# Graph attention and experts on one core: two groups of small copies move from VectorE to ScalarE, register loads change place, and the experts' small loads are waited for apart

## The chip, the core and the metric

The kernel runs on one core of a Trainium2 chip. A core has five engines with instruction queues of their own: TensorE (PE), VectorE (DVE), ScalarE (ACT), GpSimd (POOL) and SyncE (SP), which only issues transfers here. They meet through semaphores. The metric is the device time of one execution in microseconds.

## The reference

One layer of graph attention and one layer of a mixture of experts, each on normalised rows and each added to its input. There are 6250 nodes of 256 values, 100000 edges sorted by their target, plus one self edge per node, 4 heads of 64, 8 experts with a hidden width of 1024, and the best 2 experts for each node.

```python
e = leaky_relu(a_src[src] + a_dst[dst], 0.2)
m = segment_max(e, dst)                      # per target node and head
e = exp(e - m[dst]);  alpha = e / segment_sum(e, dst)[dst]
out = segment_sum(alpha[:, :, None] * h[src], dst) + bias
x = x + out
probs = softmax(ln(x) @ Wr + br); top 2, weights normalised
h = gelu(xe @ W1 + b1);  y = h @ W2 + b2     # xe = xn * ln_g + ln_b, per expert
x = x + sum of weight * y over the two chosen experts
```

## The kernel before

The program is a row of blocks: preparation of the edge lists, a schedule, the table of node rows, **attention** (about 180 to 1309 us), the router, and the **experts** (from about 1460 us to the end).

*Attention.* Target nodes lie in 49 windows of 128. Edges lie in 196 chunks of 512 (`STEP`, as 4 tiles `t` of 128). A step is one chunk met with one window; there are 244 steps, handled in 61 groups of 4 (`HS`, index `j`). Which chunk place and which window a step uses stands in small integer tables in SBUF (`ring_i`, `win_i`), and how many chunks must have come in `await_i`; engines load these numbers into registers and address tiles with them.

POOL gathers each chunk's 4 x 128 table rows (L753) into one of 16 places of `big` (`chunks_in`). A place is used again when VectorE has weighted its rows for the last time (`rows_weighted`). When a chunk has landed, POOL counts up `chunks_ready`.

The work on a group is spread over three periods of one software pipeline. In period k all engines do the marks of group k+2, the maxima and scores of group k+1 and the sums of group k. Each engine runs its part in the order of its `period` function; loops hold six periods, nine times, with some periods written out ahead of and behind them. On VectorE a period is: weight the rows of step 0 (`weight_rows`, `wrow`, L927, a long instruction of 1.2 us); stage the scores of group k+2 (`stage_scores`: copy 4 x 16 values out of the ring into `a_s`, then compute `minus`); weight step 1; `find_maxima` (a chain of small instructions on `cand`, `best`, `highest`, `cur`); the scan of the scores (`scan_scores`, L967); `merge` 0, weight 2, merge 1, weight 3; `take_segments` (`seg`); `find_scores` (`score`); `recall_nodes` of group k+2 (copy 8 numbers per step out of `dm`, the table of the nodes' values and running maxima, into `known`, and 4 of them into `cur`); merge 2, merge 3. `copied` (L155) is the helper that both groups of copies are made with. `link` and `LINKS` count a semaphore that VectorE uses to wait for its own last instruction.

ScalarE's period is: `mark_edges` (16 instructions into `dist`, one into `onehot16`) as soon as `minus` is there; the exponential of `shrink_x`; `widen`; `take_transposed` (2 copies out of `ohT_ps`); the exponential of `score`. TensorE's period is four `add_rows` (L822), and between them the transposes of the scores, `spread_nodes`, the transposes of the running maxima, `transpose_marks` and `collect_maxima`.

*Experts.* There are 56 slots of 256 tokens, each for one expert, in two buffers `b`. TensorE computes the hidden rows of slot q, then transposes the gathered rows of slot q+1 (L1659), then the product `y` of slot q. VectorE does in slot q: split the hidden rows into two parts (`split_hidden`), `take_x` of slot q+1 (scale and shift with the expert's parameters `prm_sb`), `split_weights` of slot q+1 (four long instructions if the buffer's expert is new, otherwise only counting semaphores up), then `take_y` (add `b2_sb`, weight, add what the output holds so far). SyncE loads, per slot, `prm_sb` (6 KB) and `b2_sb` (one row to all 128 partitions, 128 KB), when `y_taken` says that the buffer's slot q-2 is done, and, when the expert is new, the raw weights, after the split of the slot before. One semaphore, `prm_loaded`, counts both small loads, and TensorE waits for it in front of the transposes. An expert lasts about seven slots, so there are seven changes, each with two slots (one per buffer) that split weights.

Of the kernel before, what the change touches and what calls it, by code (L numbers as in the profile page):

```python
# [23 lines left out]
ALU = mybir.AluOpType  # L24
ACT = mybir.ActivationFunctionType
# [8 lines left out]
HS = 4  # L34
# [4 lines left out]
def gat_moe(nc, x, src, dst, gW, att_src, att_dst, gbias, Wr, br, ln_g, ln_b, W1, b1, W2, b2, out):  # L39
# [40 lines left out]
    with ctx:  # L80
# [545 lines left out]
        with ExitStack() as st:  # L626
# [5 lines left out]
            LINKS = 17  # L632
# [16 lines left out]
            known = sb("known", [P, HS, D8])  # L649
            cur = sb("cur", [P, HS, D8])  # L650
# [32 lines left out]
            a_s_staged = sem("a_s_staged")  # L683
            asT_made = sem("asT_made")
# [77 lines left out]
            def _(act):  # L762
                def mark_edges(g, b):
# [136 lines left out]
            def _(dve):  # L900
# [44 lines left out]
                def stage_scores(g, m):  # L945

                    b, r = m % 2, m % 3
                    dve.load(pos_regs[r], ring_i[0:1, bass.ds(HS * g, HS)])
                    need = dve.value_load(await_i[0:1, bass.ds(HS * g + HS - 1, 1)], min_val=1, max_val=CHUNKS)
                    dve.wait_ge(chunks_ready, need)  # L950
                    mine = places(r)
                    for j in range(HS):
                        last = copied(a_s[:, b, :, j, :], chunks_in[:, bass.ds(mine[j], 1), :, ROW:].rearrange("p o t h -> p (o t) h"))
                    last.then_inc(a_s_staged, 1)
# [25 lines left out]
                def recall_nodes(g, m, link):  # L980

                    dve.load(win_regs[m % 3], win_i[0:1, bass.ds(HS * g, HS)])
                    mine = windows(m % 3)
                    for j in range(HS):
                        last = copied(known[:, j, :], dm[:, bass.ds(mine[j], 1), :].rearrange("p o c -> p (o c)"))
                    link(last)
                    link(nc.vector.tensor_copy(cur[:, :, 0:H], known[:, :, 0:H]))  # L987
# [46 lines left out]
                def period(k, m, link):  # L1034
# [5 lines left out]
                    if sums:  # L1040
                        weight_rows(k, 0, held[0])
# [763 lines left out]
```

## Time and profile before

| | |
|---|---|
| three runs | 2256.40, 2258.98 (median), 2259.49 us |
| the profiled execution: its time, and the span of its trace | 2264.81, 2263.1 us |
| granted TensorE clock over the span | 0.869 |
| busy: PE, DVE | 1699.5 us (75%), 1762.0 us (78%) |
| busy: ACT, POOL | 922.8 us (41%), 1176.2 us (52%) |
| attention, 600 to 800 us: busy PE, DVE, ACT, POOL | 159.37, 170.08, 120.31, 136.52 of 200 us |
| experts, 1500 to 1700 us: busy PE, DVE, ACT, POOL | 178.92, 145.73, 48.66, 105.89 of 200 us |

Busy time counts the instructions that an engine itself runs; register, branch, semaphore and DMA-issuing instructions are not in it. The idle time in front of an instruction is put down to what released it; "issue" is time in which it waited for nothing that the profile shows. L12 is line 12 of the kernel. Names are the program's, without buffer numbers, so `cur` stands for `cur`, `cur_r` and `cur16`, `big` for the ring of chunks as well as for the raw weights.

### The profile page before, as it was taken

The page shows a single profiled execution, that of the slowest core. Times are in us where ns is not written, and L with a number is a line of the kernel's source. Part 1 is how long each engine was busy: PE and PEld are TensorE (multiplying, and loading weights), DVE is VectorE, ACT ScalarE, POOL GpSimd, SP SyncE. Part 2 cuts the span into 40 slices and gives each one's busy share as a digit, 9 for nine tenths or more (in the row PEclk, how much of TensorE's full clock was granted, in tenths as well). Part 3 has the DMA queues.
Part 4 walks back from the last instruction along what each step waited for, and adds up shares of the span by engine and source line. Part 5 has one row for each costly group of instructions (what it writes and reads, how often), then busy time and mean ns, then how long its engine had stood idle before and what let it go on. Part 6 is the DMA issues. An engine that isn't in the chain of part 4 may idle for free. (4 is left out here: it accounts for less than half of the span.)

```text
span 2263.1 us, 53804 instructions
## 1 busy us (share of the span) xinstructions
PE 1699.5 (75%) x15576; PEld 1518.5 (67%) x15576; DVE 1762.0 (78%) x5235; ACT 922.8 (41%) x1962; POOL 1176.2 (52%) x1182
## 2 busy tenths in 40 slices
PE   0192787787777878777787857378989889987898
PEld 0071666666666667666666646278989889887898
DVE  8772888888888888888888886777677776777775
ACT  0023665656555656565556525222212222222222
POOL 0126777776666666666666000125454555455554
PEclk9995888988898888887888965589999999999999
DMA  6323444444443444444434051524333342334322
GB/s 150 22 104 103 113 112 113 113 114 100 100 103 98 101 100 103 100 101 99 103 95 104 3 180 60 151 89 125 90 116 106 103 128 77 103 103 133 122 86 49
DMA packets 236460, 230.52 MB, mean 102 GB/s; under 512 B 139946, under 2 KB 195393, under 8 KB 236222
## 3 DMA queue, kind: packets, MB, share of 16 engines
q0 software_dynamic: 53760, 148.33, 23.9%
q1 hardware_dynamic: 143582, 79.21, 12.9%
q10 hardware_dynamic: 38912, 0.50, 1.0%
q8 instruction: 97, 1.59, 0.3%
q14 instruction: 109, 0.89, 0.1%
HBM read 194.80 MB, written 35.79 MB: 102 GB/s over the span
## 5 line engine op out<-in xcount | busy, mean ns | idle before, releaser
L753 POOL DMA_INDIRECT big<-table,edge_src x784 | 741.6, 946 | 328.3 <-issue 230.7
L822 PE MATMUL sum_ps<-wrow,onehot 128*128 128x260 f32 x1952 | 592.5, 456 | 227.0 <-DVE wrow L927 226.9
L822 PEld LDWEIGHTS sum_ps<-wrow,onehot 128*128 128x128 f32 x1952 | 421.8, 227 | 310.0 <-issue 178.7
L768 ACT ACTIVATE dist<-iota_row,minus 128x128 bf16<-128x128 f32 x976 | 291.7, 387 | 370.5 <-DVE minus L958 361.6
L1640 ACT ACTIVATE hid<-hid_ps,prm_sb 128x256 f32<-128x256 f32 x448 | 187.9, 470 | 601.5 <-PE hid_ps L1652 571.9
L927 DVE SCALAR_TENSOR_TENSOR wrow<-weight_ps,big 128x1040 f32<-128x1040 f32 x244 | 300.4, 1232 | 32.2 <-issue 27.2
L1650 PE MATMUL hid_ps<-xe_top,w_top 128*128 128x256 f32 x896 | 258.2, 288 | 39.7 <-DVE w_rest L1561 25.8
L1596 POOL DMA_INDIRECT xin<-xr,from_row x112 | 148.4, 1325 | 262.1 <-POOLq L1082 216.5
L1650 PE MATMUL y_ps<-w_top,hid_top 128*128 128x256 f32 x896 | 262.8, 293 | 2.9 <-DVE hid_rest L1561 2.9
L1651 PE MATMUL y_ps<-w_top,hid_rest 128*128 128x256 f32 x896 | 257.4, 287 | 0.0
L1652 PE MATMUL y_ps<-w_rest,hid_top 128*128 128x256 f32 x896 | 257.2, 287 | 0.0
L1651 PE MATMUL hid_ps<-xe_top,w_rest 128*128 128x256 f32 x896 | 253.4, 283 | 0.0
L1652 PE MATMUL hid_ps<-xe_rest,w_top 128*128 128x256 f32 x896 | 253.2, 283 | 0.0
L941 DVE SCALAR_TENSOR_TENSOR acc<-acc,shrink,sum_ps 128x65 f32 x976 | 207.0, 270 | 33.0 <-DVE cur L987 14.9
L1596 POOL DMA_INDIRECT sofar<-out_x,from_row x112 | 137.0, 1223 | 169.1 <-DMA out_x<-yo,to_row 135.6
L1617 POOL DMA_INDIRECT out_x<-yo,to_row x112 | 117.8, 1052 | 181.8 <-DVE yo L1758 162.7
L1650 PEld LDWEIGHTS hid_ps<-xe_top,w_top 128*128 128x128 f32 x896 | 173.6, 194 | 47.7 <-issue 38.2
L1650 PEld LDWEIGHTS y_ps<-w_top,hid_top 128*128 128x128 f32 x896 | 176.6, 197 | 3.3 <-issue 3.1
L1651 PEld LDWEIGHTS y_ps<-w_top,hid_rest 128*128 128x128 f32 x896 | 176.4, 197 | 0.0
L1652 PEld LDWEIGHTS y_ps<-w_rest,hid_top 128*128 128x128 f32 x896 | 175.5, 196 | 0.0
L1651 PEld LDWEIGHTS hid_ps<-xe_top,w_rest 128*128 128x128 f32 x896 | 173.1, 193 | 0.0
L1652 PEld LDWEIGHTS hid_ps<-xe_rest,w_top 128*128 128x128 f32 x896 | 173.0, 193 | 0.0
(256 smaller groups left out, 2847.4 us busy)
## 6 DMA issues: line engine op xcount, KB each, us to landing
big<-in_L_ffn_W SPq DMA_DIRECT2D x32, 1024.0 KB, 8.1
big<-table,edge_src POOLq DMA_INDIRECT x784
b_sb<-in_L_ffn_b SPq DMA_DIRECT2D x56, 128.0 KB
big<-in_x SPq DMA_DIRECT2D x9, 768.0 KB, 12.3
table<-hx SPq DMA_DIRECT2D x24, 264.0 KB, 2.2
xr<-xn SPq DMA_DIRECT2D x6, 903.0 KB
big<-in_x SPq DMA_DIRECT2D x6, 896.0 KB, 10.3
out_x<-big SPq DMA_DIRECT2D x6, 896.0 KB
```

Of the source, the lines that this page charges most:

```text
L753: pool.indirect_dma_start(chunks_in[:, c % PLACES_IN, t, :], None, table, bass.IndirectOffsetOnAxis(ap=src_all[:, c, t:t + 1].bitcast(U32) ...
L768: last = nc.scalar.activation(dist[:, j, t, :], iota_row[:, :], ACT.Abs, bias=minus[:, b, j, t:t + 1])
L822: last = nc.tensor.matmul(sum_ps[:, j % 2, 0:ROW], onehot[:, b, j, t, :], wrow[:, j, t, :, :].rearrange("p h c -> p (h c)"), start=(t == 0 ...
L927: nc.vector.scalar_tensor_tensor(wrow[:, j, :, :, :], wgt[:, j, :, :].unsqueeze(3).to_broadcast([P, T, H, HD + 1]), 1.0, chunks_in[:, bass ...
L941: last = nc.vector.scalar_tensor_tensor(a, a, shrink[:, b, j, h:h + 1], sum_ps[:, j % 2, cols], ALU.mult, ALU.add)
L1596: pool.indirect_dma_start(tile[:, b, t, :], None, table, bass.IndirectOffsetOnAxis(ap=from_row[:, c:c + 1], axis=0)).then_inc(loaded, 16)
L1617: pool.indirect_dma_start(out, bass.IndirectOffsetOnAxis(ap=to_row[:, c:c + 1], axis=0), yo[:, q % 2, t, :], None, bounds_check=N - 1, oob ...
L1640: nc.scalar.activation(hid[:, (c // 2) % 2, c % 2, :], hid_ps[:, c // 2, (c % 2) * TOK:(c % 2 + 1) * TOK], ACT.Gelu, bias=prm_sb[:, b, c:c ...
L1650: nc.tensor.matmul(out_ap, a_top, b_top, start=first, stop=False)
L1651: nc.tensor.matmul(out_ap, a_rest, b_top, start=False, stop=False)
L1652: return nc.tensor.matmul(out_ap, a_top, b_rest, start=False, stop=last)
```

## The change

In the attention stage, ScalarE makes both groups of small copies: it stages the scores at the start of its period (and there waits for the chunks), and recalls the nodes' rows at its end (after `cur_made`, with a new semaphore `recalled` that `find_maxima` waits for). `known` becomes 12 values wide: the node's value, a slot for the new maximum (so that `cur` is a view of `known` and the copy into it goes), and the old maximum. VectorE keeps `minus`, now ahead of the first weighting of the period, and loads both sets of registers behind the fourth one. In the experts, the parameters are loaded when the buffer's gelu is done, and waited for in `take_x`; b2 has a semaphore of its own, waited for in `take_y`; and `take_y` stands between the two halves of `split_weights`.

```diff
-            known = sb("known", [P, HS, D8])
-            cur = sb("cur", [P, HS, D8])
+            known = sb("known", [P, HS, D8 + H])
+            cur = known[:, :, 0:D8]
+            old_max = known[:, :, D8:]
...
             @block.scalar
             def _(act):
...
+                def stage_scores(g, b):
+
+                    act.load(pos_regs, ring_i[0:1, bass.ds(HS * g, HS)])
+                    need = act.value_load(await_i[0:1, bass.ds(HS * g + HS - 1, 1)], min_val=1, max_val=CHUNKS)
+                    act.wait_ge(chunks_ready, need)
+                    act.sem_inc(chunks_seen, 1)
+                    mine = [act.snap(reg, min_val=0, max_val=PLACES_IN - 1) for reg in pos_regs]
+                    for j in range(HS):
+                        last = nc.scalar.activation(a_s[:, b, :, j, :],
+                                                    chunks_in[:, bass.ds(mine[j], 1), :, ROW:].rearrange("p o t h -> p (o t) h"),
+                                                    ACT.Copy)
+                    last.then_inc(a_s_staged, 1)
+
+                def recall_nodes(g):
+
+                    act.load(win_regs, win_i[0:1, bass.ds(HS * g, HS)])
+                    mine = [act.snap(reg, min_val=0, max_val=NW) for reg in win_regs]
+                    if later(g, 1):
+                        act.wait_ge(cur_made, g)
+                    for j in range(HS):
+                        last = nc.scalar.activation(known[:, j, :].rearrange("p (a h) -> p a h", h=H)[:, 0:3:2, :],
+                                                    dm[:, bass.ds(mine[j], 1), :].rearrange("p o (a h) -> p (o a) h", h=H), ACT.Copy)
+                    last.then_inc(recalled, 1)
...
                     if marks:
+                        stage_scores(k + 2, m % 2)
                         mark_edges(k + 2, m % 2)
...
                         nc.scalar.activation(wgt, score[:, :, :, :], ACT.Exp).then_inc(weights_made, 1)
+                    if marks:
+                        recall_nodes(k + 2)
...
-                def stage_scores(g, m):
+                def load_steps(g, m):
+
+                    dve.load(pos_regs[m % 3], ring_i[0:1, bass.ds(HS * g, HS)])
+                    dve.load(win_regs[m % 3], win_i[0:1, bass.ds(HS * g, HS)])
+
+                def offset_windows(g, m):
...
                     dve.wait_ge(win_made, g + 1)
+                    dve.wait_ge(recalled, g + 1)
...
+                    if marks:
+                        offset_windows(k + 2, (m + 2) % TURN)
                     if sums:
                         weight_rows(k, 0, held[0])
-                    if marks:
-                        stage_scores(k + 2, (m + 2) % TURN)
-                    if sums:
                         weight_rows(k, 1, held[1])
...
                         weight_rows(k, 3, held[3])
                     if marks:
+                        load_steps(k + 2, (m + 2) % TURN)
                         take_segments(k + 2, (m + 2) % RING, link)
                     if maxima:
                         find_scores(k + 1, (m + 1) % 2, link)
-                    if marks:
-                        recall_nodes(k + 2, (m + 2) % TURN, link)
...
                     if not new:
+                        sp.wait_ge(gelu_done, FC * q - FC)
+                    sp.dma_start(prm_sb[:, b, :], prm[bass.ds(mine, 1)].rearrange("o p c -> p (o c)")).then_inc(prm_loaded[b], 16)
+                    if not new:
                         sp.wait_ge(y_taken, q - 1)
...
                 def transpose(q, i, b):
-                    pe.wait_ge(prm_loaded[b], 32 * (i + 1))
                     pe.wait_ge(x_gathered[b], 32 * (i + 1))
...
                     dve.wait_ge(xT_made, q + 1)
+                    dve.wait_ge(prm_loaded[b], 16 * (i + 1))
...
+                        between()
                         dve.wait_ge(w2_loaded[b], 16 * (i + 1))
...
                         if not early:
-                            split_weights(q + 1, i + b, 1 - b, False)
-                    take_y(q, i, b, new)
+                            split_weights(q + 1, i + b, 1 - b, False, between=lambda: take_y(q, i, b, new))
+                    if early or not following:
+                        take_y(q, i, b, new)
```

VectorE around the end of one period and the start of the next, inside the loop, before (ISA and REGISTER_ALU rows are waits and address computations; TENSOR_LOAD loads registers):

```order
L919 ISA
L916 ISA
L927 ISA
L927 SCALAR_TENSOR_TENSOR wrow<-weight_ps,big 128x1040
L948 ISA
L948 TENSOR_LOAD ring_i
L949 ISA
L949 TENSOR_LOAD await_i
L949 ISA x2
L919 ISA
L155 REGISTER_ALU
L155 TENSOR_SCALAR a_s<-big 128x4x4
```

The same place now:

```order
L952 ISA
L949 ISA
L989 ISA
L989 TENSOR_TENSOR minus<-wbase,dst_t 128x16
L960 ISA
L960 SCALAR_TENSOR_TENSOR wrow<-weight_ps,big 128x1040
```

The loads and the `a_s` copies are gone from between the weightings, and `minus` stands ahead of the first. VectorE behind the fourth weighting of a period, now:

```order
L960 ISA
L960 SCALAR_TENSOR_TENSOR wrow<-weight_ps,big 128x1040
L980 REGISTER_ALU
L980 TENSOR_LOAD ring_i
L981 REGISTER_ALU
L981 TENSOR_LOAD win_i
L1002 CAST seg<-ends 128x16
```

Before, `seg` followed the weighting directly, and the load from `win_i` stood behind the scores. ScalarE at the end of a period and the start of the next, inside the loop, before:

```order
L789 REGISTER_ALU
L790 ACTIVATE onehotT<-ohT_ps 128x1024
L809 ACTIVATE weight_ps<-score 128x64
L765 REGISTER_ALU
L768 ACTIVATE dist<-iota_row,minus 128x128 x16
```

The same place now, behind the exponential of `score` (L840), the first of four `known` copies and the first of four `a_s` copies shown (`...` for the others):

```order
L784 TENSOR_LOAD win_i
L785 ISA
L789 ISA
L789 ACTIVATE known<-dm 128x2x4
...
L771 ISA
L771 TENSOR_LOAD ring_i
L772 ISA
L772 TENSOR_LOAD await_i
L772 ISA x2
L775 ISA
L777 REGISTER_ALU
L777 ACTIVATE a_s<-big 128x4x4
```

Between the last exponential and the first `dist` now stand three loads and eight copies; the wait for the chunks is among the ISA rows. Counted with the multiples, ScalarE's loop body has 161 instructions before and 316 now.

## Rows read from the trace of the kernel before

**Rows 1.** Busy time by stretch: us; busy (instructions) per engine; granted clock; DMA share; GB/s.
```profile
180.00:330.00 150.00, 92.22 (x1055) 77.10 (x1056) 100.45 (x394) 85.02 (x174) 113.39 (x121) 0.75 0.44 111
600.00:800.00 200.00, 159.37 (x1734) 131.71 (x1733) 170.08 (x651) 120.31 (x245) 136.52 (x145) 0.87 0.41 103
```

**Rows 2.** Waits, 400 to 1000 us (total, times, longest); the page's group of gathers.
```profile
ACT dist L768 <- DVE minus L958: 185.9, 33, 9.1
...
L753 POOL DMA_INDIRECT big<-table,edge_src x784 | 741.6, 946 | 328.3 <-issue 230.7
```

**Rows 3.** VectorE in order of time: start, us, instruction, [idle before <- releaser].
```profile
805.63 1.24 DVE L927 SCALAR_TENSOR_TENSOR wrow<-weight_ps,big 128x1040 f32<-128x1040 f32 x1 [3.58 <-issue]
...
819.33 0.22 DVE L1032 TENSOR_TENSOR score<-score,edge_bank 128x64 f32<-128x64 f32 x1
820.07 0.56 DVE L155 TENSOR_SCALAR known<-dm 128x8 f32 x4 [0.51 <-issue]
...
821.14 0.29 DVE L941 SCALAR_TENSOR_TENSOR acc<-acc,shrink,sum_ps 128x65 f32 x1 [0.31 <-DVE cur L987]
...
823.42 1.24 DVE L927 SCALAR_TENSOR_TENSOR wrow<-weight_ps,big 128x1040 f32<-128x1040 f32 x1
825.02 0.62 DVE L155 TENSOR_SCALAR a_s<-big 128x16 f32 x4 [0.36 <-issue]
825.67 0.17 DVE L958 TENSOR_TENSOR minus<-wbase,dst_t 128x16 f32<-128x16 int32 x1
825.81 1.24 DVE L927 SCALAR_TENSOR_TENSOR wrow<-weight_ps,big 128x1040 f32<-128x1040 f32 x1
826.97 0.15 DVE L993 TENSOR_SCALAR absent<-win_bank 128x4 f32<-128x4 f32 x1
...
841.05 1.24 DVE L927 SCALAR_TENSOR_TENSOR wrow<-weight_ps,big 128x1040 f32<-128x1040 f32 x1
```

**Rows 4.** POOL in order of time: gathers without a wait, and the last one's start.
```profile
180.37 0.95 POOL L753 DMA_INDIRECT big<-table,edge_src  x1 [0.30 <-issue]
...
289.24 0.95 POOL L753 DMA_INDIRECT big<-table,edge_src  x1 [0.30 <-issue]
...
1242.60 0.95 POOL L753 DMA_INDIRECT big<-table,edge_src  x1 [0.30 <-issue]
```

**Rows 5.** VectorE in order of time: second staging, last scan, last merge of the stage.
```profile
216.10 0.63 DVE L155 TENSOR_SCALAR a_s<-big 128x16 f32 x4 [8.52 <-POOLq L744]
...
1276.09 1.20 DVE L967 TENSOR_TENSOR_SCAN runmax<-resT,first_ps 16x512 f32<-16x512 f32 x1
...
1308.42 0.86 DVE L941 SCALAR_TENSOR_TENSOR acc<-acc,shrink,sum_ps 128x65 f32 x4 [1.06 <-PE sum_ps L822]
```

**Rows 6.** ScalarE in order of time, one period of the attention stage.
```profile
825.88 4.78 ACT L768 ACTIVATE dist<-iota_row,minus 128x128 bf16<-128x128 f32 x16 [5.65 <-DVE minus L958]
...
832.60 0.21 ACT L802 ACTIVATE shrink<-shrink_x 128x16 f32<-128x16 f32 x1
...
835.78 1.94 ACT L790 ACTIVATE onehotT<-ohT_ps 128x1024 bf16<-128x1024 bf16 x2 [1.18 <-PE ohT_ps L863]
837.60 0.24 ACT L809 ACTIVATE weight_ps<-score 128x64 f32<-128x64 f32 x1
```

**Rows 7.** Experts: a wait from 1480 us on; VectorE, then TensorE, around one change of expert.
```profile
PE xeT_ps L1659 <- DMA b_sb<-in_L_ffn_b: 46.6, 26, 4.1
...
1827.76 0.69 DVE L1752 TENSOR_TENSOR yb<-y_ps,b_sb 128x512 f32<-128x512 f32 x1 [1.88 <-PE y_ps L1652]
...
1857.48 1.23 DVE L1558 CAST w_top<-big 128x2048 fp32r<-128x2048 f32 x1 [1.46 <-issue]
...
1878.98 0.69 DVE L1752 TENSOR_TENSOR yb<-y_ps,b_sb 128x512 f32<-128x512 f32 x1 [5.44 <-PE y_ps L1652]
...
1861.28 0.38 PE L1650 MATMUL hid_ps<-xe_top,w_top 128*128 128x256 f32 x1 [1.19 <-DVE w_rest L1561]
...
1869.93 1.12 PE L1659 MATMUL xeT_ps<-ident,xin 128*128 128x128 f32 x4 [2.91 <-DMA b_sb<-in_L_ffn_b]
```

More of the change, by code:

```diff
@@ L631, in gat_moe @@
             TURN = 6
-            LINKS = 17
+            LINKS = 15
             chunks_in = big[:, 0:PLACES_IN * T * TROW].rearrange("p (n t c) -> p n t c", n=PLACES_IN, t=T)
@@ L683, in gat_moe @@
             a_s_staged = sem("a_s_staged")
+            chunks_seen = sem("chunks_seen")
+            recalled = sem("recalled")
             asT_made = sem("asT_made")
@@ L762, in _ @@
             def _(act):
+                win_regs = [act.alloc_register(f"recall_win{j}") for j in range(HS)]
+                pos_regs = [act.alloc_register(f"stage_place{j}") for j in range(HS)]
+                def stage_scores(g, b):
[18 more added lines that the diff above has]
+                    last.then_inc(recalled, 1)
                 def mark_edges(g, b):
@@ L943, in merge @@
                     last.then_inc(merged, 1)
-                def stage_scores(g, m):
+                def load_steps(g, m):
+                    dve.load(pos_regs[m % 3], ring_i[0:1, bass.ds(HS * g, HS)])
+                    dve.load(win_regs[m % 3], win_i[0:1, bass.ds(HS * g, HS)])
+                def offset_windows(g, m):
                     b, r = m % 2, m % 3
[L948 to L954, printed above, removed]
                     dve.wait_ge(edges_loaded[r], 16 * 3 * HS * (g // RING + 1) if isinstance(g, int) else loads_of(g, m))
@@ L978, in take_segments @@
                                             ALU.subtract).then_inc(seg_made, 1)
[L980 to L987, printed above, removed]
                 def find_maxima(g, mine, link):
@@ L1013, in find_maxima @@
                     keep(1)
-                    link(nc.vector.tensor_tensor(best[:, :, :], old[:, :, :], known[:, :, H:].rearrange(by_head), ALU.max))
+                    link(nc.vector.tensor_tensor(best[:, :, :], old[:, :, :], old_max.rearrange(by_head), ALU.max))
                     if later(g, 1):
@@ L1068, in _ @@
                 before_loop = link.count[0]
-                assert before_loop == 6 + (LOOP0 + 1) * LINKS, before_loop
+                assert before_loop == 4 + (LOOP0 + 1) * LINKS, before_loop
                 with dve.Fori(0, LOOPS) as i:
@@ L1511, in gat_moe @@
             prm_loaded = [sem(f"slot_prm_loaded{b}") for b in range(2)]
+            b2_loaded = [sem(f"slot_b2_loaded{b}") for b in range(2)]
             x_gathered = [sem(f"x_gathered{b}") for b in range(2)]
@@ L1719, in take_x, with split_weights @@
                     nc.vector.tensor_reduce(weight[:, b, :], weigh[:, b, :, :], X, ALU.add).then_inc(weigh_made, 1)
-                def split_weights(q, i, b, new):
+                def split_weights(q, i, b, new, between=lambda: None):
                     def fresh():
@@ L1734, in same @@
                         dve.sem_inc(w1_split[b], 2)
+                        between()
                         dve.wait_ge(w2_loaded[b], 16 * (i + 1))
@@ L1751, in take_y @@
                     dve.wait_ge(y_made, q + 1)
+                    dve.wait_ge(b2_loaded[b], 16 * (i + 1))
                     nc.vector.tensor_tensor(yb[:, :, :], y_ps[:, b, :].rearrange("p (t d) -> p t d", t=NT),
```

11 lines of the change are left out of this document (5 added, 6 removed).

## The prediction

> **What bounds the kernel now.** I read the busy times in two stretches first, then who waits for whom, then one period of each engine in order of time, because averages over the whole span mix stages with different limits. In the steady attention stretch the reader is to see VectorE (DVE) busy for 170.1 of 200 us, GpSimd (POOL) for 136.5 and ScalarE (ACT) for 120.3 [rows 1]. Busy shares do not settle which one leads, so the waits come next. ACT stands 185.9 us in 33 periods (5.6 us in each) for `minus`, which VectorE writes. The gathers on POOL have 328.3 us of idle in front of them over the whole stage, 230.7 of them the 0.3 us of issue between two gathers, so about 98 us are waits of another kind, for a place of the ring, which VectorE frees with `wrow` [rows 2]. VectorE itself waits for nobody in the period shown: every gap before its instructions is "issue" or its own previous instruction [rows 3]. So VectorE paces this stage, with a period of 841.05 - 823.42 = 17.63 us, and once in six periods 3.58 us more at the loop's branch [rows 3].
>
> The second limit is POOL. From 180.37 to 289.24 it issues 88 gathers without one wait, 108.87 / 87 = 1.2514 us apart. There are 784 gathers for 61 periods, so 12.85 gathers or 16.08 us in each period. Nothing in the change touches that.
>
> The expert stage is a chain on TensorE; its matmuls wait 46.6 us in all for the broadcast of b2 in front of the transposes, in 26 of the slots [rows 7].
>
> **Attention, part by part: VectorE.** (1) The score staging leaves: between two `wrow` at 823.42 and 825.81 lie 2.39 us; with nothing between them the step is 826.97 - 825.81 = 1.16; `minus` stays and takes 825.81 - 825.67 = 0.14. Saved: 1.09 us. (2) The recall leaves: from the end of the last score instruction (819.33 + 0.22 = 819.55) to the first merge at 821.14, 1.59 us. The merges behind it need sums that TensorE has made by then, at most a few tenths late for the second. (3) The register loads now stand behind the fourth `wrow`. One load of four registers cost 820.07 - 819.33 = 0.74 us in the open [rows 3]; two of them are 1.48, and the cover is 1.16. So they cost between 0 (hidden) and 1.48 (no cover at all); I take 0.2, near the difference. New period: 17.63 - 1.09 - 1.59 + 0.2 = 15.15 us, and with 3.58 / 6 = 0.6 for the branch 15.75. The ends are 15.5 and 17.0.
>
> **ACT.** Its period now is 837.60 + 0.24 - 825.88 = 11.96 us, of which 1.18 is a wait for the transposes: 10.78 of work [rows 6]. Added are eight small copies. The trace shows none on ACT; the nearest rows are the small exponential (0.21) and one of sixteen `dist` steps (4.78 / 16 = 0.30), so 1.7 to 2.4 us. Added are also one load of four registers (0.74 by VectorE's row) and the ring and await loads with their wait, which on VectorE took up to 825.02 - 823.42 = 1.60 us. Sum: 14.8 to 15.5 us, 15.4 to 16.1 with a loop branch like VectorE's. All of it falls into the 5.65 us that ACT now idles [rows 6], and `minus` comes about 2.4 us earlier for it, since it moves ahead of the first `wrow` and out from behind the staging. The added wait is that for the chunks: behind it on ACT stand the marks, the shrink exponential, the widening and the transposed copies, and TensorE's score transposes wait for the staged scores. VectorE needs the recalled rows only at its `absent` step, some 2.4 us after its period starts.
>
> One rule speaks against this part. VectorE's row shows 3.58 us of issue at the loop's return [rows 3]; ACT's loop body grows from 161 to 316 instructions, as the order of the two programs lists them. The Trainium skill, "Runtime: NRT & Kernel Launch", Instruction fetch mechanics, says that instructions are fetched ahead only in sequence, through a window of two blocks of 256, and that a taken branch out of that window stalls. By it the old body could be inside the window and the new one not, so ACT would now pay a return stall in nine iterations; that is the 0.6 already in the sum of ACT above, so the result of the sum is the same, but it brings ACT's upper end to POOL's 16.08 and gives weight to the second rival. That ACT pays it before cannot be told from these rows, as its wait for `minus` covers it.
>
> **What is late next.** 15.75 for VectorE and 15.4 to 16.1 for ACT are below POOL's 16.08, so POOL becomes the pace: ring places come free earlier than it asks for them. Then the stage's end follows from POOL alone. The first gathers start as before; the last of the 784 would start at 180.37 + 782 x 1.2514 = 1159.0 instead of 1242.60 [rows 4]. A group's scores are staged about 3.2 us after its last gather has started (the 28th starts at 180.37 + 26 x 1.2514 = 212.9, the staging at 216.10 [rows 5]), so the last chunk is there at 1162.2. From there: staging about 0.9, transposes and hand-over about 1.1, then what now runs from the last scan at 1276.09 to the stage's last merge at 1308.42 + 0.86, which is 33.2, less one recall (1.6), plus about 0.8 because the marks now start only with the chunk. That is 34.4 and gives 1196.6 against 1309.3: **112.7 us saved**. With VectorE alone it would have been 61 x (17.63 - 15.15) = 151; the difference of 38 is what POOL keeps.
>
> **Experts.** TensorE's wait for b2 goes, since the transposes then wait for the gathered rows only. It is not all gained. The large waits sit in the two slots behind each of the seven changes of expert, where VectorE works without a gap: it splits weights, takes y, splits the hidden rows, and the next split (1857.48) starts when it is through, whatever TensorE did. So in the first of the two slots TensorE gets to the end sooner and then waits longer for w_rest (today 1.19 us at 1861.28). In the second slot, 2.91 us of wait at 1869.93 go, and the slow matmuls behind them with it; about 1 us comes back, because the last pair of hidden rows is split too late for the product [rows 7]. I count half of 46.6, 23 us, and 2 us for the small waits of plain slots: **25 us**. The ends are 0 (VectorE holds all of it) and 47 plus a little for the clock. Taking y ahead of the second half of the split costs nothing: the sum of VectorE's work in between is the same, y is long made there, the w2 parts are wanted about 6 us later, and the next weight load waited for both before too. SP sends the small parameters one slot earlier and b2 at the old time; b2 is wanted only when y is made.
>
> **Sum.** 112.7 + 25 = 138 of the profiled 2264.8 us, which is 5.8 us above the median of the runs shown (2258.98). From the median: 2259 - 138 = 2121 us.
>
> **Rivals.**
> - *Several engines close to 16 us hand delay to each other* (VectorE 15.75, ACT up to 16.1, TensorE busy 159.4 of 200 us [rows 1], each with its branch stall), so that the stage goes at about 16.6 us. For it: the margins are a few tenths, and a group needs three or four new chunks in turn, so POOL's work is uneven. Against it: the ring holds about five chunks of slack. Price: 0.5 x 54 = 27, so 2148 us. Register loads that are not hidden end here too.
> - *The expert stage gives all its b2 wait* and the clock with it: another 22 to 30 us, 2095 us. Against it is VectorE's unbroken work at each change of expert.
> - *TensorE's clock.* It was granted 0.87 of full speed in the steady stretch (2.4 GHz most of the time, 1.2 GHz the rest) and 0.75 in 180 to 330 us, where VectorE still waited for chunks [rows 1]. A stage paced by POOL could look like the latter. The 88 gathers without a wait lie in that same stretch, so the pace was held at 0.75 too; I give this no chance of its own but keep it in the range.
> - *Slower than before:* ACT, at the head of its period, holds the marks until the chunks are in, and its in-order chain of staging, marks, widening, transposed copies, exponential and recall becomes the longest cycle. It decides once ACT's period is over 17.63, which takes 6.9 us for eight copies and three loads instead of 4.0 to 4.7. At 19 us a period the stage is 61 x 1.4 = 85 longer, less 25 in the experts: 2319 us. Only if a copy with an address from a register costs ACT some 0.3 us more than any small row shows.
>
> **How the numbers follow.** My forecast (POOL paces, 2110 to 2135) has 0.58, the second pace 0.24, the larger expert gain 0.12, the slower case 0.04, and 0.02 is left for a change that does next to nothing. The likeliest is 2121. The range for 8 in 10 reaches from the larger gain to a little beyond the second pace: 2095 to 2162. Within 0.2% (4.5 us, about what a measurement of this kernel can tell from no change) lies only the last case: faster 0.95, same 0.01, slower 0.04.
>
> **What would show it.** In the profile after: gathers 1.25 us apart with hardly a wait for `wrow` (a few us instead of some 98); the last gather near 1159; the idle time of ACT before `dist` replaced by a wait for the gathers, before the first staging copy; VectorE's gaps before the scan or the merges instead of none; periods of 15 and 20 us in turn with a mean of 16.1. In the experts, no wait of the transposes for b2, and longer waits for w_rest at the changes. Wrong would be: POOL still waiting for `wrow` (then VectorE, TensorE or ACT paces); a small copy of ACT over 0.35 us; more than 0.6 us of issue behind the fourth `wrow`; an expert stage shortened by under 10 or over 40 us.

## The result, and the profile after

The changed kernel takes 2130.76 us, the median of 4 executions (2128.76 to 2133.56), beside 2258.64 us for the kernel before (4 executions): ratio 0.9436, 95% interval 0.942 to 0.9453, so 127.9 us faster. Forecast were 2121 us in a range of 2095 to 2162.

The profiled execution took 2128.77 us, its span is 2127.0 us, and TensorE was granted 0.887 of full speed in the mean (0.869 before). From 600 to 800 us it was 0.90, with 0.87 before [rows 1], so a lower clock, which the prediction kept in its range, did not come:

```profile
600.00:800.00 200.00, 169.33 (x1919) 142.87 (x1920) 174.63 (x625) 148.71 (x384) 151.27 (x160) 0.90 0.46 114
```

First the page of the kernel after, its groups of gathers and of `dist` (busy and mean ns, then idle before them and its releaser):

```profile
L756 POOL DMA_INDIRECT big<-table,edge_src x784 | 741.9, 946 | 244.9 <-issue 236.1
...
L798 ACT ACTIVATE dist<-iota_row,minus 128x128 bf16<-128x128 f32 x976 | 290.8, 386 | 0.6 <-DVE minus L989 0.5
```

Beside [rows 2] the reader is to see two things. Of the 328.3 us in front of the gathers 244.9 are left, nearly all of them issue, so GpSimd hardly waits any more. Its busy time in the row of 600 to 800 us is still only 151.27 of 200 us, below VectorE's 174.63, since the 0.30 us of issue between two gathers are not in it. ScalarE's wait for `minus` is gone. The waits of the kernel after from 400 to 1000 us (total, times, longest) say where it went:

```profile
POOL big L756 <- issue: 140.5, 457, 0.9
ACT a_s L777 <- POOLq L747: 100.0, 27, 9.6
...
DVE acc L974 <- PE sum_ps L855: 21.2, 35, 1.8
...
POOL big L756 <- DVE wrow L960: 4.6, 15, 0.3
```

ScalarE now waits in front of its first staging copy for the announced chunks, and GpSimd waits 4.6 us for `wrow`. In the same window of the kernel before it was 61.1:

```profile
POOL big L753 <- DVE wrow L927: 61.1, 29, 6.2
```

The gathers stand 1.25 us apart up to the last; GpSimd at the end of its list, in order of time:

```profile
1157.86 0.95 POOL L756 DMA_INDIRECT big<-table,edge_src  x1 [0.30 <-issue]
1159.11 0.95 POOL L756 DMA_INDIRECT big<-table,edge_src  x1 [0.30 <-issue]
```

In [rows 4] the last one starts at 1242.60. VectorE over one period without a wait for chunks on its path, the answer to [rows 3]:

```profile
803.28 2.39 DVE L960 SCALAR_TENSOR_TENSOR wrow<-weight_ps,big 128x1040 f32<-128x1040 f32 x2
...
812.55 1.22 DVE L960 SCALAR_TENSOR_TENSOR wrow<-weight_ps,big 128x1040 f32<-128x1040 f32 x1
813.71 0.18 DVE L1002 CAST seg<-ends 128x16 bf16<-128x16 f32 x1
...
817.94 1.24 DVE L960 SCALAR_TENSOR_TENSOR wrow<-weight_ps,big 128x1040 f32<-128x1040 f32 x1
```

The period is 817.94 - 803.28 = 14.66 us, where it was 17.63. More went with the recall than the prediction took. It read 1.59 us in the period before the one that it measured; in the period of 17.63 us itself the last score instruction and the first merge of the kernel before were these:

```profile
836.94 0.22 DVE L1032 TENSOR_TENSOR score<-score,edge_bank 128x64 f32<-128x64 f32 x1
...
839.10 0.86 DVE L941 SCALAR_TENSOR_TENSOR acc<-acc,shrink,sum_ps 128x65 f32 x4 [0.66 <-DVE cur L987]
```

Between them lie 839.10 - 837.16 = 1.94 us. The two register loads stand between the `wrow` at 812.55 and `seg` at 813.71; the step is 1.16 us, what it would be with nothing between them. ScalarE over the same time, the answer to [rows 6]:

```profile
806.34 4.77 ACT L798 ACTIVATE dist<-iota_row,minus 128x128 bf16<-128x128 f32 x16
...
816.91 0.49 ACT L789 ACTIVATE known<-dm 128x8 f32 x4
820.76 0.58 ACT L777 ACTIVATE a_s<-big 128x16 f32 x4 [3.35 <-POOLq L747]
...
841.87 0.22 ACT L777 ACTIVATE a_s<-big 128x16 f32 x1 [9.56 <-POOLq L747]
```

The eight added copies take 0.49 + 0.58 us. Then come 3.35 us of waiting in one period and 9.56 in the next: the pace is set by the arrival of chunks. The last `merge` of the stage ends at 1199.13, in [rows 5] at 1309.28, so 110.2 us of the profiled difference of 136.0 are gained here:

```profile
1163.66 0.58 ACT L777 ACTIVATE a_s<-big 128x16 f32 x4 [4.79 <-POOLq L747]
...
1198.27 0.86 DVE L974 SCALAR_TENSOR_TENSOR acc<-acc,shrink,sum_ps 128x65 f32 x4 [1.19 <-PE sum_ps L855]
```

The rest lies in the experts. Waits there of the kernel after, from 1360 us on:

```profile
DVE yb L1779 <- PE y_ps L1676: 76.6, 42, 3.9
...
PE hid_ps L1674 <- DVE w_rest L1583: 50.2, 14, 3.9
```

The transposes wait for b2 no more (46.6 us in [rows 7]), and 50.2 us of waiting for `w_rest` stand in 14 slots. In the kernel before it was 25.8:

```profile
PE hid_ps L1650 <- DVE w_rest L1561: 25.8, 13, 3.3
```

So 24.4 us of the 46.6 come back as a longer wait for VectorE's weights.

### The profile page after: what moved, and what is told of

It reads as the page before. It is cut to its first block and busy times, and to the rows that moved or that the text cites. A ratio compares the mean times of both kernels' runs of the same rounds, so it can differ in the third digit from the quotient of the medians.

```text
span 2127.0 us, 54133 instructions
## 1 busy us (share of the span) xinstructions
PE 1649.7 (78%) x15576; PEld 1481.7 (70%) x15576; DVE 1665.7 (78%) x4686; ACT 974.6 (46%) x2451; POOL 1161.5 (55%) x1182
## 3 DMA queue, kind: packets, MB, share of 16 engines
q8 instruction: 97, 1.59, 0.3%
q14 instruction: 142, 1.16, 0.2%
## 5 line engine op out<-in xcount | busy, mean ns | idle before, releaser
L756 POOL DMA_INDIRECT big<-table,edge_src x784 | 741.9, 946 | 244.9 <-issue 236.1
L855 PE MATMUL sum_ps<-wrow,onehot 128*128 128x260 f32 x1952 | 553.4, 433 | 141.0 <-DVE wrow L960 141.0
L855 PEld LDWEIGHTS sum_ps<-wrow,onehot 128*128 128x128 f32 x1952 | 396.9, 214 | 212.6 <-issue 116.4
L1674 PE MATMUL hid_ps<-xe_top,w_top 128*128 128x256 f32 x896 | 265.3, 296 | 66.1 <-DVE w_rest L1583 50.2
L1620 POOL DMA_INDIRECT xin<-xr,from_row x112 | 130.5, 1166 | 235.8 <-POOLq L1103 189.8
L1675 PE MATMUL y_ps<-w_top,hid_rest 128*128 128x256 f32 x896 | 250.6, 280 | 0.0
L1676 PE MATMUL y_ps<-w_rest,hid_top 128*128 128x256 f32 x896 | 250.5, 280 | 0.0
L1641 POOL DMA_INDIRECT out_x<-yo,to_row x112 | 132.4, 1183 | 180.9 <-DVE yo L1785 162.6
L1620 POOL DMA_INDIRECT sofar<-out_x,from_row x112 | 124.9, 1115 | 159.1 <-DMA out_x<-yo,to_row 125.0
L1674 PEld LDWEIGHTS y_ps<-w_top,hid_top 128*128 128x128 f32 x896 | 168.8, 188 | 6.3 <-issue 3.2
L1675 PEld LDWEIGHTS y_ps<-w_top,hid_rest 128*128 128x128 f32 x896 | 169.3, 189 | 0.0
```

What stands on the lines that cost most here:

```text
L756: pool.indirect_dma_start(chunks_in[:, c % PLACES_IN, t, :], None, table, bass.IndirectOffsetOnAxis(ap=src_all[:, c, t:t + 1].bitcast(U32) ...
L855: last = nc.tensor.matmul(sum_ps[:, j % 2, 0:ROW], onehot[:, b, j, t, :], wrow[:, j, t, :, :].rearrange("p h c -> p (h c)"), start=(t == 0 ...
L1620: pool.indirect_dma_start(tile[:, b, t, :], None, table, bass.IndirectOffsetOnAxis(ap=from_row[:, c:c + 1], axis=0)).then_inc(loaded, 16)
L1641: pool.indirect_dma_start(out, bass.IndirectOffsetOnAxis(ap=to_row[:, c:c + 1], axis=0), yo[:, q % 2, t, :], None, bounds_check=N - 1, oob ...
L1674: nc.tensor.matmul(out_ap, a_top, b_top, start=first, stop=False)
L1675: nc.tensor.matmul(out_ap, a_rest, b_top, start=False, stop=False)
```

## The experiments

Two more numbers are used for each run. One is the mean period of the attention stage, taken from VectorE's `minus` steps, one in each period. The other is the length of the experts, from the first transpose of `xe` to the last `yb`. For the kernel before they are 18.14 and 786.3 us, for the one after 16.01 and 760.5. The rows for the period have the count, min/median/max ns and first and last start. The kernel before:

```profile
L958 DVE TENSOR_TENSOR minus<-wbase,dst_t x40: 174/176/210, 426.1 to 1133.5; 128x16 f32<-128x16 int32 x40
```

The kernel after:

```profile
L989 DVE TENSOR_TENSOR minus<-wbase,dst_t x46: 174/176/235, 418.1 to 1138.6; 128x16 f32<-128x16 int32 x44, 128x16 f32<-128x16 f32 x2
```

(1133.5 - 426.1) / 39 = 18.14 and (1138.6 - 418.1) / 45 = 16.01.

**The two halves of the change apart.** e1 (`e1_attention_only`) is the code of after up to the experts and the code of before from there; e2 is the other way round. e1 against the kernel after, cut:

```diff
-                    dve.wait_ge(b2_loaded[b], 16 * (i + 1))
...
+                    pe.wait_ge(prm_loaded[b], 32 * (i + 1))
...
-                            split_weights(q + 1, i + b, 1 - b, False, between=lambda: take_y(q, i, b, new))
+                            split_weights(q + 1, i + b, 1 - b, False)
```

> The attention stage as changed, the expert stage as before. My theory (the two parts add, attention gives about 110 us and the experts about 26 in the profiled executions): 2259 - 104 = about 2155 us, since the measured medians differ by 128 and the experts give 26 of it; the stage's last merge ends near 1199 us in the trace. Rival (the parts hang together, because the stages meet at the same end and one of them carries all): 2131 or 2233 us.

> The expert stage as changed, the attention stage as before. My theory: 2259 - 26 = 2233 us (2228 to 2238), with no wait of the transposes for b2. Rival, the whole wait of 46.6 us is given back, as a stage on TensorE alone would do: 2212 us.

Measured: 2151.97 us (ratio 0.9518, 0.9495 to 0.9541) and 2241.84 us (0.9923, 0.9904 to 0.9941), beside 2259.3. Attention alone gives 107.3 us, the experts alone 17.5, and on top of the new attention 21.2. The experts take 782.9 us in e1 and 763.3 in e2. The two parts are independent within some 4 us, and the profiled before, with 786.3 us in its experts, was at the long end. e1 has 36.2 us of waiting for b2 and 31.3 for `w_rest` there; against the kernel after, 18.9 of the 36.2 come back, again about half.

**Is it the gathers that pace?** Three gathers a chunk instead of four, from the 17th chunk on, in the kernel after (e3) and in the one before (e4). A quarter of those chunks' rows is left out, so the sums of these two kernels are not the reference's.

```diff
-                    for t in range(T):
+                    for t in range(T if c < PLACES_IN else T - 1):
                         pool.indirect_dma_start(
```

> The changed kernel, but from the 17th chunk on only three of the four gathers of a chunk are made (the fourth tile keeps old rows, so that part of the sums is not the reference's). My theory, POOL's gathers pace the changed attention stage at 16.08 us a period: POOL then needs 12.1, and the pace falls to VectorE's (14.7 us a period plus a loop branch of some 3.5 us every six periods, 15.3), so about 61 x 0.75 = 45 us less than the changed kernel, 2085 us (2070 to 2100). Rival, ScalarE or the hand-overs between the engines pace it at about 16: no change, 2125 to 2133 us.

> The kernel before, with the same gathers left out (part of the sums is not the reference's). My theory, VectorE paces the attention stage of before: no change, 2255 to 2260 us, and POOL waits for places for some 200 us more. Rival, POOL already held part of the pace before (in the early periods, or through contention of its transfers): 10 to 40 us less.

Measured: e3 2112.34 us (ratio 0.935, 0.9335 to 0.9366), e4 2261.25 us (1.0007, 0.9998 to 1.0017). So the gathers did not pace before: in e4 GpSimd's wait for `wrow` from 400 to 1000 us grows from 61.1 to 222.0 us, and no time is won. They do after, but the next limit is close: only 18.4 us come. Waits of e4, then of e3, from 400 to 1000 us:

```profile
POOL big L753 <- DVE wrow L927: 222.0, 66, 8.4
...
POOL big L756 <- DVE wrow L960: 162.8, 54, 7.4
...
ACT a_s L777 <- issue: 55.4, 33, 5.6
...
DVE acc L974 <- PE sum_ps L855: 18.9, 25, 1.9
...
DVE runmax L998 <- PE first_ps L865: 4.4, 6, 0.8
```

The `minus` steps of e3, and its merges with first and last start (in the kernel after the last merge starts at 1198.9):

```profile
L989 DVE TENSOR_TENSOR minus<-wbase,dst_t x47: 174/175/188, 412.1 to 1141.0; 128x16 f32<-128x16 int32 x44, 128x16 f32<-128x16 f32 x3
...
L974 DVE SCALAR_TENSOR_TENSOR acc<-acc,shrink,sum_ps x976: 246/272/285, 234.3 to 1180.0; 128x65 f32 x196
```

GpSimd waits for `wrow` again. The mean period is (1141.0 - 412.1) / 46 = 15.85 us. My expectation of e3 (45 us less) missed: it had VectorE's own steps and the loop's return, 15.3 us, but no waits. In e3 VectorE waits 18.9 + 4.4 = 23.3 us for TensorE in some 38 periods, 0.6 in each, and 14.66 + 0.6 for the return + 0.6 gives about the 15.85. So the limit behind the gathers is VectorE together with its waits for TensorE. VectorE at the loop's return in e3:

```profile
824.76 0.86 DVE L974 SCALAR_TENSOR_TENSOR acc<-acc,shrink,sum_ps 128x65 f32 x4 [1.71 <-PE sum_ps L855]
829.03 0.17 DVE L989 TENSOR_TENSOR minus<-wbase,dst_t 128x16 f32<-128x16 int32 x1 [3.41 <-issue]
```

**What the covered register loads are worth.** e5 is e3, with the same rows left out, and has the two loads moved out from behind the fourth `wrow` (with four gathers GpSimd would hide part of their price).

```diff
-                        load_steps(k + 2, (m + 2) % TURN)
                         take_segments(k + 2, (m + 2) % RING, link)
                     if maxima:
                         find_scores(k + 1, (m + 1) % 2, link)
+                    if marks:
+                        load_steps(k + 2, (m + 2) % TURN)
```

> The kernel with three gathers a chunk (2112.3 us), and on top of it VectorE's two register loads a period taken out from behind the fourth wrow and put behind the scores, with no long instruction over them. As in the kernel with three gathers a part of the sums is left out. Theory 'VectorE's own work is next behind the gathers': the loads cost 0.74 us each in the open, 1.2 to 1.5 us a period over some 50 periods, 60 to 75 us: 2170 to 2190 us. Rival 'the next limit is a loop of hand-overs in which VectorE stands and waits': the loads fall into its waits and cost under 25 us: 2112 to 2137 us.

Measured: 2150.82 us (0.9515, 0.9498 to 0.9532), 38.5 more than e3: neither the 60 to 75 of the one theory nor the under 25 of the other. VectorE in e5 behind the scores, in order of time:

```profile
815.88 0.22 DVE L1055 TENSOR_TENSOR score<-score,edge_bank 128x64 f32<-128x64 f32 x1
817.07 0.86 DVE L974 SCALAR_TENSOR_TENSOR acc<-acc,shrink,sum_ps 128x65 f32 x4 [0.97 <-issue]
```

Its `minus` steps:

```profile
L989 DVE TENSOR_TENSOR minus<-wbase,dst_t x45: 174/176/177, 421.8 to 1148.8; 128x16 f32<-128x16 int32 x44, 128x16 f32<-128x16 f32 x1
```

Two loads leave VectorE idle for 0.97 us, one for 0.51 [rows 3]. The period is 16.52, 0.67 more than in e3, since part of the 0.97 falls where VectorE waited for sums: from 400 to 1000 us these waits are 12.1 us in e5 and 18.9 in e3. Under the `wrow` they cost nothing.

**The recall back on VectorE.** e6 is the kernel after in which VectorE makes the five small copies of the recall itself; the staging stays on ScalarE.

```diff
+                    for j in range(HS):
+                        last = copied(known[:, j, :], dm[:, bass.ds(mine[j], 1), :].rearrange("p o c -> p (o c)"))
+                    link(last)
+                    link(nc.vector.tensor_copy(cur[:, :, 0:H], known[:, :, 0:H]))
```

> The changed kernel with one part undone: VectorE recalls the nodes' rows itself again (five small copies); ScalarE keeps the staging of the scores. VectorE's period is then 14.66 + 1.6 = 16.3 us and with a sixth of the stall at the loop's branch 16.8, above the 16.08 of the gathers. Theory 'GpSimd paces, VectorE close behind': the stage goes at 16.5 to 16.9 us, over 54 periods 20 to 45 us more: 2150 to 2175 us, and POOL waits for wrow again, some 30 to 60 us. Rival 'VectorE has slack since it waits for chunks': no difference, 2128 to 2138 us. Rival 'what counts is the chain of the recall, not the work': over 2190 us.

Measured: 2159.32 us (0.9559, 0.9543 to 0.9575), 28.6 more than after, in the range. One part of the expectation missed: GpSimd does not wait. A wait of e6 from 400 to 1000 us:

```profile
POOL big L756 <- DVE wrow L958: 5.9, 14, 1.5
```

Its gathers, its merges and its `minus` steps, each with first and last start:

```profile
L756 POOL DMA_INDIRECT big<-table,edge_src x784: 940/946/1149, 178.3 to 1162.6; - x196
...
L972 DVE SCALAR_TENSOR_TENSOR acc<-acc,shrink,sum_ps x976: 245/273/285, 235.2 to 1226.9; 128x65 f32 x196
...
L987 DVE TENSOR_TENSOR minus<-wbase,dst_t x44: 174/176/177, 425.4 to 1139.8; 128x16 f32<-128x16 int32 x44
```

The last gather starts 3.5 us later than after, but the stage ends 28 us later. The last `minus` of the stage starts at 1186.9, 27.5 us behind the one of the kernel after. The ring of gathered chunks takes VectorE's lag in: at (1139.8 - 425.4) / 43 = 16.61 us a period it falls behind by 0.6 in each and works the lag off behind the last gather. That GpSimd hardly waits is thus no proof that it sets the end.

**How much room ScalarE has.** 12, 24 and 60 more small copies a period (e7, e11, e12), which nothing reads:

```diff
                 def mark_edges(g, b):

+                    for n in range(12):
+                        nc.scalar.activation(spare[:, n, :], wbase[:, 0:16], ACT.Copy)
                     act.wait_ge(minus_made, g + 1)
```

> The changed kernel with twelve more small copies of 16 elements a period on ScalarE, between the staging and the marks, 0.12 to 0.15 us each, 1.4 to 1.8 us a period. Nothing reads them. Theory 'ScalarE has slack': it waits 2.7 us a period for chunks, which takes most of it up: 2130 to 2145 us. Rival 'ScalarE's chain of marks is one of several engines that hand delay to each other': each microsecond of it comes through at more than half, 0.7 to 1.8 us over 60 periods: 2170 to 2235 us.

> The changed kernel with 24 small copies of 16 elements a period on ScalarE between the staging and the marks (the 12 of the run before took 0.20 us each and cost nothing), 4.8 us a period. ScalarE's period with its hand-overs is then 13.6 + 4.8 = 18.4 us, 19.0 with a sixth of a loop return. Theory of the slower rival 'ScalarE's in-order chain decides once it is over the gathers' 16.08': 2.3 to 2.9 us in some 56 periods, 130 to 160 us more than the changed kernel: 2260 to 2290 us. If ScalarE had more slack than that, 2150 to 2240 us; if the marks' delay goes on to VectorE and TensorE and comes back, over 2300 us.

> The changed kernel with 60 small copies a period on ScalarE between the staging and the marks. In the run with 24 they took 2.63 us (0.106 us apart, though each lasts 0.20) and ScalarE's shortest period was 14.5 us, so 60 add 3.8 us to that: 18.35 us, and with a sixth of a loop return of some 3 us 18.85. Theory 'ScalarE's in-order chain decides once it is over the 16.0 us of the gathers': 2.85 us in each of the last 50 to 59 periods, 140 to 170 us, 2270 to 2300 us, and POOL waits for wrow again. Rival 'the ring of gathered chunks and the two groups that ScalarE is ahead take up a part of it, as they took up 24 us where VectorE recalled the rows': 2245 to 2270 us.

Measured: 2130.63 us (0.9436, 0.9418 to 0.9454), 2131.44 us (0.9385, 0.9366 to 0.9403; on the ratio see the last section) and 2266.63 us (1.0041, 1.0027 to 1.0056). So 12 and 24 copies cost nothing, and e11 came out 129 us below the lower end of its expectation. ScalarE in e11:

```profile
807.96 0.58 ACT L778 ACTIVATE a_s<-big 128x16 f32 x4 [1.20 <-issue]
...
822.56 0.58 ACT L778 ACTIVATE a_s<-big 128x16 f32 x4 [0.51 <-issue]
...
954.61 2.63 ACT L797 ACTIVATE spare<-wbase 128x16 f32<-128x16 f32 x24
```

24 copies take 2.63 us, not 4.8: each lasts 0.20 us, but they start (2.63 - 0.20) / 23 = 0.106 apart. The Trainium skill, "ScalarE: Activation LUTs", What ACT_TABLE_LOAD costs, says that such an instruction takes 186 ns plus 0.833 for each element of a row and that neighbours overlap by about 93 ns; for 16 elements that gives an estimate of 0.199 and 0.106 us, and these rows agree with both. With its copies ScalarE's period is 14.60 us, 0.51 of it idle, under the gathers' pace. In e12 ScalarE is the pace itself:

```profile
622.60 0.53 ACT L778 ACTIVATE a_s<-big 128x16 f32 x4
...
640.34 0.52 ACT L778 ACTIVATE a_s<-big 128x16 f32 x4
...
693.55 0.52 ACT L778 ACTIVATE a_s<-big 128x16 f32 x4
...
713.43 0.58 ACT L778 ACTIVATE a_s<-big 128x16 f32 x4 [2.06 <-issue]
```

Its period is 17.74 us and once in six 19.88, so 2.1 us for the loop's return and hardly any idle time in the others; the mean by the `minus` steps is (1134.4 - 421.0) / 39 = 18.29. Against 16.01 that is 2.28 in each of 60 periods, 137 us, and 135.9 are measured. So the ring takes in nothing of it that shows. The result lies below the 2270 to 2300 us of my theory and in the range of its rival, but not for the rival's reason: the period came out shorter than the 18.85 I took, as the 14.5 us from e11 still held idle time and the return cost 2.1 and not 3. The kernel is 0.4% slower than the one before, though its experts are those of after. Its attention stage ends 27.9 us later (the last merges start at 1336.9 and 1309.0), of which the mean periods, 18.29 and 18.14, give 9; the rest was not followed up.

ScalarE in e3, at the end of a plain period and at the next return of the loop:

```profile
619.88 0.58 ACT L777 ACTIVATE a_s<-big 128x16 f32 x4 [0.87 <-issue]
...
638.97 0.58 ACT L777 ACTIVATE a_s<-big 128x16 f32 x4 [4.72 <-issue]
```

Where ScalarE has waited for transposes shortly before, as here, its register loads do show: e3 has 55.4 us of issue in front of the staging in 33 periods, the returns among them.

**The two parts of the experts' change apart.** e9 takes y behind the whole split again and keeps the separate waits; e10 keeps the new place of y and waits for both small loads together ahead of the transposes. e9 against the kernel after:

```diff
-                            split_weights(q + 1, i + b, 1 - b, False, between=lambda: take_y(q, i, b, new))
-                    if early or not following:
-                        take_y(q, i, b, new)
+                            split_weights(q + 1, i + b, 1 - b, False)
+                    take_y(q, i, b, new)
```

> The changed kernel with one part of the experts undone: y is taken behind the whole split of the next weights again, not between its two halves; b2 and the small parameters stay waited for apart. Theory 'the gain of the experts is TensorE's wait for b2': the place of y is worth nothing: 2129 to 2134 us. Rival 'an earlier y frees out_x, b2's place and TensorE's bank sooner, and that is part of the gain': 5 to 15 us more than the changed kernel, 2136 to 2146 us.

> The changed kernel with the other part of the experts undone: y stays between the halves of the split, but the small parameters and b2 come behind each other on one semaphore and the transposes wait for both. Theory 'the gain is the wait for b2': it comes back, less what an earlier y gives b2: 12 to 23 us more, 2143 to 2154 us. Rival 'the place of y made the gain, b2 then comes early enough by itself': under 8 us more, 2129 to 2138 us.

Measured: 2133.27 us (2131.79 to 2135.92) and 2135.90 us (2130.74 to 2138.05), side by side with e11 (2131.44), whose experts are those of after. That is 1.8 and 4.5 us more, with intervals of the ratio that overlap (0.9369 to 0.9396, 0.9373 to 0.9406, and e11's). In the profiles the experts take 765.2 us in e9 and 768.2 in e10, with 760.5 after and 782.9 in e1. Either part alone brings most of the gain. The result of e9 is the one of its theory; in e10 the theory (12 to 23 us more) missed and the rival came, so the place of y is not worth nothing, but brings most of the gain by itself. e10 against the kernel after, cut, and its wait for b2:

```diff
+                    pe.wait_ge(prm_loaded[b], 32 * (i + 1))
...
-                    dve.wait_ge(b2_loaded[b], 16 * (i + 1))
```

```profile
PE xeT_ps L1681 <- DMA b_sb<-in_L_ffn_b: 9.5, 13, 1.8
```

With y taken earlier, b2's place comes free earlier, and the wait for it, 46.6 us before and 36.2 in e1, becomes 9.5 although the transposes still wait for it. That the earlier place of y is what frees b2's place earlier is read from the program; no run has it alone.

**A faster version.** e8 has ScalarE make the two `w_top` copies of a new expert's weights, which VectorE made, from the third slot on.

```diff
+                        act.wait_ge(w1_loaded[b], 16 * (i + 1))
+                        nc.scalar.activation(w1_top[:, b, :, :].rearrange("p k f -> p (k f)"), w1_raw.rearrange("p k f -> p (k f)"), ACT.Copy).then_inc(w1_split[b], 1)
```

> The changed kernel with one thing added in the experts: the two bfloat16 casts of a new expert's weights (w_top) are made by ScalarE, from the third slot on, and VectorE only makes the remainders. TensorE waits 50.2 us in 14 slots for w_rest of VectorE, 3.6 us in each, and VectorE saves some 2.5 us in each of 14. Theory 'VectorE's unbroken work at a change of expert sets these waits': 20 to 35 us less than the changed kernel: 2096 to 2111 us. Rival 'the casts on ScalarE stand in front of the GELUs of the next slot and of the same raw weights for longer': no gain or a loss, 2128 to 2150 us.

Measured: 2114.87 us (2111.92 to 2116.6; ratio 0.9354, 0.9339 to 0.937), 15.9 less than after: faster than both kernels, though less than expected. Waits of e8 from 1360 us on:

```profile
PE hid_ps L1696 <- DVE w_rest L1583: 32.6, 14, 2.5
...
ACT w_top L1671 <- DMA big<-in_L_ffn_W: 31.7, 14, 2.9
ACT w_top L1673 <- DMA big<-in_L_ffn_W: 18.9, 14, 1.6
```

TensorE's wait for `w_rest` falls from 50.2 to 32.6 us, and ScalarE now stands in front of its casts until the weights are loaded, so this transfer may be late next; no run tests it.

## Why the prediction was right, and where its sizes were off

- *GpSimd becomes the pace.* Right, by e3 and e4 together. The last gather was put at 1159.0 and starts at 1159.11.
- *VectorE's period* was put at 15.15 without the branch and is 14.66, so 0.5 too high. The recall took 1.94 us in the period measured and not 1.59, and the loads 0 and not 0.2, since 1.16 us of cover hide a pair that leaves 0.97 idle in the open (e5). The upper end of 1.48 counted the whole step of 0.74 twice, in which the instruction before still ran; the idle time in that row is 0.51. With the branch the prediction had 15.75, and e3 measures 15.85: that is luck, as 0.6 of the 15.85 are waits for TensorE, which the prediction put at nothing but a few tenths for the second merge.
- *What GpSimd keeps* was put at 38 us, the distance to VectorE alone. In e3 the last merge starts at 1180.0 and in the kernel after at 1198.9, so the gathers keep only 19. The forecast did not suffer from it, because the stage's end was added up from the gathers.
- *ScalarE's period* was mis-sized: 14.8 to 15.5 us predicted. From 805.85 to 820.76 in the profile after it is 14.91 with 3.35 of waiting, so 11.6 us of own steps; in e12 17.74 less the 6.4 of 60 copies, 0.106 each, is 11.4. The copies were taken at 1.7 to 2.4 us and are 1.07, because they overlap. The 2.3 us for loads vanish where ScalarE has work queued (no idle time in front of the staging in e12) and are up to 1.2 where it has waited just before (e3).
- *The stage's end* was put at 1196.6 and is 1199.13. The chunk was there 1.5 us later than the 1162.2 of the sum, as the last staging starts at 1163.66, and the steps behind it took 1.1 longer.
- *Experts:* 25 us predicted, 25.8 in the two profiles, 17.5 to 21.2 by medians. Its reason, that half of the 46.6 us comes back as waiting for `w_rest`, is borne out: 24.4 do. The term is 4 to 7.5 us too high for the median. "Taking y ahead of the second half of the split costs nothing" holds, but falls short: it is by itself worth most of the gain (e10), and so are the separate waits (e9), so the two edits overlap.
- *The last step, from the profiled sum to the median,* is the one that failed most: 138 us were taken from 2259. The sum of the profiled pair is 136.0 and so hardly off, but the profiled before took 6.2 us more than the median of 2258.64 and the profiled after 2.0 less than its own. The terms had been sized on an execution longer than most (its experts 786.3 us, with 784.5 in e4's profile and 782.9 in e1's, which run the same code there). These 8.2 us explain most of the miss of 9.8 us.
- *Rivals.* The second pace of 16.6 did not come: the mean period is 16.01, and ScalarE, which was to make it likely, has over 2.5 us of room (e11). Delay handed from TensorE to VectorE is real, though, 0.6 a period in e3, and the gathers' pace covers it. The larger expert gain did not come. The mechanism of the slower rival is real: e12 reaches it with 18.29 us a period, and is 0.4% slower than before. It takes 60 copies more, not eight. Whether 17.63 is the threshold no run shows, as none has a ScalarE period between e11's 14.60 and e12's 17.74.
- *The loop's return.* ScalarE pays for it: 4.72 us of issue at one return in e3, whose loop body is the new one of 316 instructions, with 0.87 in a plain period, and 2.1 us in e12, whose body has 676. The Trainium skill, "Runtime: NRT & Kernel Launch", Instruction fetch mechanics, has a taken branch out of the window stall; the two bodies agree with that. Whether the old one of 161 paid it too no run here shows.

## What to carry to other kernels

When work moves off the pacing engine, compute the second limit first, and expect a third close behind: here the 151 us predicted for VectorE alone became 110, and 129 where the gathers were fewer (e3). Look for the pace with an experiment on both kernels (one gather less in each), since an engine without waits may still not set the end while a ring takes the lag in. Small copies in a row on ScalarE cost their distance, about half their duration, and VectorE's register loads cost nothing behind an instruction longer than them.

## What the runs showed of the hardware that was not expected

- Copies of 16 elements on ScalarE last 0.20 us and start 0.106 us apart.
- Two register loads in a row leave VectorE idle for 0.97 us, and for nothing under a `wrow` of 1.22 us; ScalarE's three loads do not show either where it has long instructions queued (e12), and leave up to 1.2 us idle where it has waited shortly before (e3).
- At a return of the loop 4.72 us of issue stand on ScalarE in e3, and 2.1 where its work was queued up to the branch (e12). On VectorE it is 3.41 in e3 and 3.58 in [rows 3].
- Measured beside e9 to e11 the kernel before took 2274.5 us (2269.1 to 2278.2, 9 executions), beside the others 2257.3 to 2260.0. e1 to e4, e5 to e8, e9 to e11 and e12 ran on four different chips. The relatives of the kernel after did not follow: e11 took 2131.44 there and e7 2130.63 elsewhere. Ratios of that group are therefore lower by 0.005 for the same time (e11's and e7's), and e9 and e10 were compared with e11 instead. The granted clock of before was 0.862 to 0.872, as elsewhere, so it does not explain this. A pace set by the gathers' issue that differs less from chip to chip than one set by VectorE would fit; it was not tested.
